# Layer 0's second masks shared between VectorE and GpSimd in both halves, and the written orders up to the second product rearranged

## The chip, the cores and the metric

One NeuronCore of a Trainium2 chip runs the whole program in one launch. The metric is device time in microseconds (us) of one execution. The kernel before takes 360.03 us (median of 3 runs, 359.98 to 360.18).

## The reference, cut to what matters

Four graph layers run one after the other over 2048 nodes with 64 features and one adjacency matrix `adj` (2048 x 2048, int32). After each, x = layernorm(x + layer(x)).

```
layers 0, 2, 3 (graph attention, slope s = 0.2, 0.2, 0.01):
    Wh = x @ W;  e[i,j] = leaky_relu(Wh[i]@a1 + Wh[j]@a2, s)
    att = softmax over j of (e where adj > 0, else very low)
    out = elu(att @ Wh)
layer 1 (Taylor attention):
    h centred and scaled to unit length;  k = h @ w_k;  q = h @ w_q
    a = adj * softmax(k @ q.T / sqrt(8));  a = a / rowsum(a)
    result = a + (a@a)/2 + ((a@a)@(a@a))/6;  out = result @ h
```

The kernel never forms a@a: it multiplies the attention onto h four times ("first product" to "fourth product", each of 2048 x 2048 by 2048 x 64 in two f16 parts).

## The kernel before, in words

**Tiles.** 2048 nodes are 16 tiles of 128 partitions, or 4 groups (g) of 4 tiles. The adjacency lies in SBUF as fp8. It is loaded in 16 **units**: unit u covers half the output nodes (units 0 to 7: groups 0 and 1, units 8 to 15: groups 2 and 3) and two tiles of the input nodes. GpSimd issues the 16 loads first thing (L482), 256 KB each in SBUF.

**Layer 0** uses that exp(leaky_relu(a+b)) is one of two products of factors, chosen by the sign of a+b. For each unit, ScalarE writes signs (`signs_act`, L576, two instructions of 128x1024), VectorE turns them into a first mask (`masks_dve`, L1114: signs AND adj; it waits for the signs and for the load of that unit), and the second mask is adj minus the first one. The second mask is made by VectorE (`second_dve`, L1123) or by GpSimd (`masks_pool`, L462), as the tuple `SECOND_BY_DVE[0]` says: units 0 to 7 on VectorE, 8 to 15 on GpSimd. TensorE multiplies each mask by the values in three bf16 pieces (`unit_pe`, L1669): `unit_pe(pe, 0, (p,), jp)` is output **pair** p (two tiles of output nodes) with unit jp of p's half, 4 matmuls of 195 columns for each of the two masks, 8 in all; 8 pairs x 8 units x 8 = 512 matmuls. Pairs 0 to 3 use units 0 to 7, pairs 4 to 7 units 8 to 15. Three PSUM places serve the pairs in turn: pair p can begin only when pair p-3 has been summed by VectorE (`pair_dve`, L1132, which signals `pair_read`). `rows_dve` (L1146 to L1153) makes h of a group from two pairs, `residual_dve`, `statistics_dve` and `layer_norm_dve` the layer norm; `exp_act` is the exponential of elu.

**Layer 1's preparation.** For each group: `turn_h_pe`, `turned_act`, `keys_pe`, `scaled_keys_dve` and `keys_dve` (split keys in `k_stack`), `stack_pe`, `stack_act` (L662). `length_norm_pool` and `split_rows` are GpSimd's part. When both masks of a unit are done, its adjacency is turned over in place, by ScalarE for odd units (`hide_act`, L658, 1.9 us each) and by VectorE for even ones (`hide_dve`, L1041).

**Layer 1's maxima.** 32 score pairs (`max_pe`, 4 matmuls of 512 columns) are copied by ScalarE (`max_act`, L675) and folded into a running maximum by VectorE (`max_dve`, L971); then per group a join (L980), a turn (`turn_max_pe`), a reduction (L986) and a split (`max_parts`, GpSimd for groups 0 and 1, VectorE for 2 and 3).

**Layer 1's attention.** 32 score pairs again (`pair_scores_pe`), an exponential on ScalarE (`exp_pair_act`, L687), its f16 part by ScalarE for odd pairs (`part_pair_act`, L692) and by VectorE for even ones (L1019), the rest by VectorE (`rest_pair_dve`, L1028), and the first product of it (`first_product_pe`, L1869, 16 matmuls). The maxima and the pairs share three PSUM places; `MIXED` says how many pairs of scores are interleaved with the last maxima. The second to fourth products (L1893) and layers 2 and 3 follow.

**What sets the order.** Every engine runs a queue in program order, and these queues are written out by hand, one call after the other, with semaphore waits inside the helpers. No planner runs at build time. A wait holds everything behind it on its engine.

Of the kernel before, what the change touches and what calls it, by code (L numbers as in the profile page):

```python
# [36 lines left out]
def graph_layers(nc, x_in, xT_in, adj_in, weights_in, out, slopes):  # L37
# [36 lines left out]
    with ExitStack() as ctx:  # L74
# [245 lines left out]
        SECOND_BY_DVE = [tuple(range(8)), (0, 1, 2, 3, 4, 5, 6, 7, 9, 11, 13, 15), (0, 1, 2, 3, 4, 5, 6, 7, 9, 11, 13, 15)]  # L320
# [154 lines left out]
        def _(pool):  # L475
# [13 lines left out]
            split_rows(pool, 0)  # L489
            length_norm_pool(pool, 2)  # L490
            split_rows(pool, 1)
# [206 lines left out]
        MIXED = 2  # L698
# [92 lines left out]
        def _(act):  # L791
# [16 lines left out]
            hide_act(act, 7)  # L808
            hide_act(act, 9)
            turned_act(act, turn_at("h", 0), 0)  # L810
            hide_act(act, 11)
            hide_act(act, 13)
            hide_act(act, 15)
            exp_act(act, 0, 2)
            turned_act(act, turn_at("h", 1), 1)
            stack_act(act, 0)
            turned_act(act, turn_at("h", 2), 2)
            max_act(act, 0)
            stack_act(act, 1)
            max_act(act, 1)  # L820
            exp_act(act, 0, 3)
            for n in range(2, 7):
                max_act(act, n)
            stack_act(act, 2)
            max_act(act, 7)
            max_act(act, 8)
            turned_act(act, turn_at("h", 3), 3)
            for n in range(9, 16):
                max_act(act, n)
# [4 lines left out]
            max_act(act, 28)  # L834
            max_act(act, 29)
            exp_pair_act(act, 0)
            turned_max_act(act, 1)
            exp_pair_act(act, 1)
            max_act(act, 30)
            max_act(act, 31)  # L840
            part_pair_act(act, 1)
            exp_pair_act(act, 2)
            turned_max_act(act, 2)
            exp_pair_act(act, 3)
            exp_pair_act(act, 4)
            part_pair_act(act, 3)
            exp_pair_act(act, 5)
            part_pair_act(act, 5)
            turned_max_act(act, 3)
            for n in range(6, 14, 2):  # L850
# [3 lines left out]
            for n in range(14, 26, 4):  # L854
# [6 lines left out]
            for n in range(26, 32, 2):  # L861
                exp_pair_act(act, n)
                exp_pair_act(act, n + 1)
                part_pair_act(act, n + 1)
# [475 lines left out]
        def _(dve):  # L1340
# [28 lines left out]
            values_in_pieces(dve, 0, 1, 1)  # L1369
            masks_dve(dve, 0, 1, 2)  # L1370
            last_piece(dve, 0, 1)
            second_dve(dve, 0, 1, 2)
            masks_dve(dve, 0, 2, 3)
            values_in_pieces(dve, 0, 2, 1)
            second_dve(dve, 0, 2, 3)
# [4 lines left out]
            second_dve(dve, 0, 3, 4)  # L1380
            later_weights_dve(dve)
            masks_dve(dve, 0, 4, 5)
            hide_dve(dve, 0)
            second_dve(dve, 0, 4, 5)
            bounds_dve(dve)
            masks_dve(dve, 0, 5, 6)
            hide_dve(dve, 2)
            second_dve(dve, 0, 5, 6)
            masks_dve(dve, 0, 6, 7)
            hide_dve(dve, 4)  # L1390
            second_dve(dve, 0, 6, 7)
            masks_dve(dve, 0, 7, 8)
            hide_dve(dve, 6)
            second_dve(dve, 0, 7, 8)
            masks_dve(dve, 0, 8, 9)
# [5 lines left out]
            masks_dve(dve, 0, 10, 12)  # L1401
            pair_dve(dve, 0, 2)
            residual_dve(dve, 0, 0, 0)
            masks_dve(dve, 0, 12, 13)
            hide_dve(dve, 10)
            pair_dve(dve, 0, 3)
            masks_dve(dve, 0, 13, 14)
            rows_dve(dve, 0, 1)
            masks_dve(dve, 0, 14, 15)
            hide_dve(dve, 12)  # L1410
            residual_dve(dve, 0, 1, 0)
            masks_dve(dve, 0, 15, 16)
            hide_dve(dve, 14)
            residual_dve(dve, 0, 0, 1)
            statistics_dve(dve, 0, 0)
            residual_dve(dve, 0, 1, 1)
            layer_norm_dve(dve, 0, 0, 2)
            statistics_dve(dve, 0, 1)
            pair_dve(dve, 0, 4)
            unit_rows_dve(dve, 0)  # L1420
            layer_norm_dve(dve, 0, 0, 3)
            pair_dve(dve, 0, 5)
            scaled_keys_dve(dve, 0)
            rows_dve(dve, 0, 2)
            keys_dve(dve, 0)
            residual_dve(dve, 0, 2, 0)
            layer_norm_dve(dve, 0, 1, 2)
            residual_dve(dve, 0, 2, 1)
            layer_norm_dve(dve, 0, 1, 3)
            statistics_dve(dve, 0, 2)  # L1430
            unit_rows_dve(dve, 1)
            layer_norm_dve(dve, 0, 2, 2)
            scaled_keys_dve(dve, 1)
            keys_dve(dve, 1)
            pair_dve(dve, 0, 6)
            pair_dve(dve, 0, 7)
            scaled_keys_dve(dve, 2)
            rows_dve(dve, 0, 3)
            keys_dve(dve, 2)
            residual_dve(dve, 0, 3, 0)  # L1440
            max_dve(dve, 1)
            residual_dve(dve, 0, 3, 1)
            unit_rows_dve(dve, 2)
# [8 lines left out]
            layer_norm_dve(dve, 0, 2, 3)  # L1452
# [4 lines left out]
            max_dve(dve, 11)  # L1457
            layer_norm_dve(dve, 0, 3, 3)
            for n in range(12, 20):
                max_dve(dve, n)  # L1460
# [12 lines left out]
            lower_max_dve(dve, 1)  # L1473
            max_dve(dve, 27)
            turned_max_dve(dve, 2)
            max_dve(dve, 28)
            lower_max_dve(dve, 2)
            max_dve(dve, 29)
            max_parts(dve, 2, m_step_dve)
            part_pair_dve(dve, 0)  # L1480
            rest_pair_dve(dve, 0)
            max_dve(dve, 30)
            max_dve(dve, 31)
            join_max_dve(dve, 3)
            rest_pair_dve(dve, 1)
            turned_max_dve(dve, 3)
            part_pair_dve(dve, 2)
            lower_max_dve(dve, 3)
            rest_pair_dve(dve, 2)
            max_parts(dve, 3, m_step_dve)  # L1490
            part_pair_dve(dve, 4)
            for n in range(3, 6):
                rest_pair_dve(dve, n)
            for n in range(6, 10, 2):
# [7 lines left out]
            for n in range(12, 20, 4):  # L1502
# [6 lines left out]
            product_sums_dve(dve, 0, 1)  # L1509
            part_pair_dve(dve, 20)  # L1510
            for n in range(19, 22):
                rest_pair_dve(dve, n)
            part_pair_dve(dve, 22)
            product_rows_dve(dve, 0, 1)
            rest_pair_dve(dve, 22)
            part_pair_dve(dve, 24)
            for n in range(23, 26):
                rest_pair_dve(dve, n)
            part_pair_dve(dve, 26)
            product_sums_dve(dve, 0, 2)  # L1520
            rest_pair_dve(dve, 26)
# [384 lines left out]
        def _(pe):  # L1906
# [17 lines left out]
            unit_pe(pe, 0, (1, 0, 2), 0)  # L1924
# [3 lines left out]
            wnorm_pe(pe)  # L1928
            for jp in range(3, 5):
                unit_pe(pe, 0, (2,), jp)  # L1930
            unit_pe(pe, 0, (0, 1), 4)
            unit_pe(pe, 0, (0, 2), 5)
            unit_pe(pe, 0, (0,), 6)
# [159 lines left out]
```

## Time and profile before

| | us |
|---|---|
| time, median of 3 runs | 360.03 |
| time of the profiled execution | 359.99 |
| its span in the trace | 357.8 |
| busy in the span: TensorE, VectorE, ScalarE, GpSimd | 340.2, 277.7, 229.2, 84.5 |
| loads of the adjacency, issue to landing, median | 22.7 |

The span is what the trace covers; 2.2 us of the measured time lie around it. The busy shares are averages over stages with different limits, so they are read stage by stage. A matmul's recorded duration includes its pipeline, so the rate of TensorE is read from runs of matmuls (time from the first start, divided by their number), not from the duration of one.

### The profile page before, as it was taken

To read this page: it belongs to the slowest core of one execution; us is meant where nothing else is said; L and a number is where in the kernel's file an instruction comes from. 1 tells how busy PE (TensorE), PEld (TensorE's weight loads), DVE (VectorE), ACT (ScalarE), POOL (GpSimd) and SP (SyncE) were. 2 spreads that over 40 slices of the span, in tenths; PEclk is the share of its full clock that TensorE was granted. 3 is DMA by queue.
4 is the path that set the end of the run, shared out by engine and by line. 5 is a ranking of instruction groups with operands and counts; after the bars stand their busy time and mean duration, and the time that the engine had idled before them with its cause. 6 is when DMAs were issued, how large, how long until landed. Compare 5 with 4: busy or idle time off the path is not lost.

```text
span 357.8 us, 9800 instructions
## 1 busy us (share of the span) xinstructions
PE 340.2 (95%) x4065; PEld 296.4 (83%) x4065; DVE 277.7 (78%) x677; ACT 229.2 (64%) x286; POOL 84.5 (24%) x106
## 2 busy tenths in 40 slices
PE   8899989989999999999999999999999999999991
PEld 5688989744446677689999999999999999899991
DVE  2997999898999999994533322358979979979995
ACT  3999996599999989760000000027999849899530
POOL 8415457462220000000000000122103433213332
PEclk9999999999999999999999999999999999999997
DMA  8999930000000000000000000000000000000000
GB/s 143 105 150 106 107 31 0 3 1 2 0 3 0 2 2 3 0 4 2 3 2 2 4 2 2 2 4 2 0 3 2 2 3 2 1 2 2 2 31 29
DMA packets 5835, 6.81 MB, mean 19 GB/s; under 512 B 416, under 2 KB 5280, under 8 KB 5792
## 3 DMA queue, kind: packets, MB, share of 16 engines
q0 software_dynamic: 4352, 4.20, 12.7%
q1 hardware_dynamic: 1296, 1.73, 1.5%
q8 instruction: 33, 0.54, 0.6%
q10 hardware_dynamic: 144, 0.26, 0.2%
q14 instruction: 10, 0.08, 0.1%
HBM read 18.24 MB, written 0.52 MB: 52 GB/s over the span
## 4 chain that ended last, share of the span: by engine, by line
PE 40%; DVE 23%; ACT 14%; DMA 9%; issue 7%; POOL 5%; POOLq 0%; ACTq 0%; DVEq 0%
PE psum L1893 23%; DMA adj<-adj_t 9%; ACT prob L576 8%; DVE prob L1028 5%; PE psum L1901 4%; PE psum L1902 4%; PE psum L1869 4%; PE psum L1669 3%; POOL adj L482 3%; DVE prob L1132 2%; DVE prob L1114 2%; DVE y L1171 2%; ACT prob L675 2%; DVE stats L874 1%; DVE prob L1149 1%
## 5 line engine op out<-in xcount | busy, mean ns | idle before, releaser
L1669 PE MATMUL psum<-prob 128*128 128x195 bf16 x1536 | 141.3, 249 | 4.2 <-DVE prob L1132 2.0
L1669 PEld LDWEIGHTS psum<-prob 128*128 128x128 fp8e4 x1536 | 134.4, 96 | 8.0 <-DVE prob L1132 3.2
L576 ACT ACTIVATE prob<-r_row,sd 128x1024 int8<-128x1024 f32 x96 | 101.6, 1141 | 0.2
L1893 PE MATMUL psum<-val,prob 128*128 128x128 f16 x1536 | 87.3, 218 | 0.0
L1893 PEld LDWEIGHTS psum<-val,prob 128*128 128x128 f16 x1536 | 86.6, 97 | 0.1
L528 ACT ACTIVATE xT<-psum 128x256 f32<-128x256 f32 x12 | 4.5, 377 | 81.0 <-PE psum L1567 76.0
L1901 PE MATMUL psum<-adj,hide 128*128 128x512 fp8e4 x128 | 48.6, 379 | 2.0 <-ACT r_row L662 1.4
L1902 PE MATMUL psum<-r_row 72*128 72x512 bf16 (+1 forms) x128 | 48.6, 380 | 0.0
L428 POOL TENSOR_SCALAR v<-mv 128x4 f32<-128x4 f32 (+1 forms) x13 | 5.5, 421 | 167.1 <-DVE mv L881 167.1
L932 DVE TENSOR_REDUCE e<-psum 128x256 f32<-128x512 f32 x12 | 8.3, 691 | 43.6 <-PE psum L1893 43.6
L1114 DVE TENSOR_TENSOR prob<-prob,adj 128x512 int32<-128x512 int32 x48 | 34.0, 713 | 7.9 <-ACT prob L576 4.7
L462 POOL TENSOR_TENSOR prob<-adj,prob 128x512 int32<-128x512 int32 x16 | 22.5, 1408 | 54.6 <-DVE prob L1114 54.6
L1869 PEld LDWEIGHTS psum<-val,prob 128*128 128x128 f16 x512 | 30.4, 97 | 5.0 <-DVE prob L1028 0.9
L1869 PE MATMUL psum<-val,prob 128*128 128x129 f16 x512 | 32.5, 220 | 0.1
L675 ACT ACTIVATE prob<-psum 128x1024 f16<-128x1024 f32 x32 | 30.4, 1034 | 1.5 <-PE psum L1902 1.4
L1901 PEld LDWEIGHTS psum<-adj,hide 128*128 128x128 bf16 x128 | 12.6, 98 | 17.2 <-ACT r_row L662 3.0
L1028 DVE TENSOR_TENSOR prob<-xT,prob 128x1024 f16<-128x1024 f32 x22 | 26.4, 1221 | 0.4 <-ACT prob L692 0.2
L687 ACT ACTIVATE xT<-psum,cst 128x1024 f32<-128x1024 f32 x22 | 24.0, 1111 | 4.0 <-PE psum L1902 2.6
L1132 DVE TENSOR_REDUCE prob<-psum 128x260 f32<-128x780 f32 x24 | 22.5, 959 | 2.1 <-PE psum L1669 2.1
L1123 DVE TENSOR_TENSOR prob<-adj,prob 128x512 int32<-128x512 int32 x32 | 22.9, 714 | 0.2
L971 DVE TENSOR_TENSOR prob<-prob 128x1024 f16<-128x1024 f16 x28 | 19.6, 704 | 2.5 <-ACT prob L675 2.3
L1902 PEld LDWEIGHTS psum<-r_row 72*128 72x128 bf16 (+1 forms) x128 | 12.5, 98 | 10.7
(126 smaller groups left out, 367.2 us busy)
## 6 DMA issues: line engine op xcount, KB each, us to landing
adj<-adj_t POOLq DMA_DIRECT2D x16, 256.0 KB, 22.7
x<-x_rows SPq DMA_DIRECT2D x1, 512.0 KB, 8.1
out_rows<-x SPq DMA_DIRECT2D x3, 128.0 KB, 1.8
wts<-weights SPq DMA_DIRECT2D x1, 278.0 KB, 4.3
xT<-x_turned ACTq DMA_DIRECT2D x1, 256.0 KB, 3.3
xT<-x_turned SPq DMA_DIRECT2D x1, 256.0 KB, 3.5
wts<-weights SPq DMA_DIRECT2D x1, 131.0 KB, 3.1
out_rows<-x SPq DMA_DIRECT2D x2, 64.0 KB, 1.7
```

The lines of the kernel that those rows point to most:

```text
L576: act.activation(signs[:, gs, jt, :], r_row[:, gs, :], ACT.Sign, bias=sd[:, al, jt, 1:2]).then_inc(signs_ready, 1)
L675: act.activation(to, max_pair(n), ACT.Copy, scale=MAX_SCALE).then_inc(max_copied, 1)
L687: act.activation(att_stage[n % 3], pair(n), ACT.Exp, scale=SCORE_SCALE, bias=cst[:, 1:2]).then_inc(exp_done, 1)
L1028: dve.tensor_tensor(to[:, :, 1, :], att_stage[n % 3], to[:, :, 0, :], ALU.subtract).then_inc(pa_ready, 1)
L1114: dve.tensor_tensor(unit(mask_words[0], u), unit(mask_words[0], u), unit(adj_words, u), ALU.bitwise_and).then_inc(mask0_ready, 1)
L1123: dve.tensor_tensor(unit(mask_words[1], u), unit(adj_words, u), unit(mask_words[0], u), ALU.bitwise_xor).then_inc(second_ready, 1)
L1132: dve.tensor_reduce(to, parts, AX_X, ALU.add).then_inc(pair_read, 1)
L1669: last = pe.matmul(pair_sums(n)[:, t, m, :], mask[m][:, g, jt, i * PART:(i + 1) * PART], upper[al][:, jt, m].rearrange("p k f -> p (k f)") ...
L1869: last = pe.matmul(first_sums(q), prob16[:, g, jt, a, q * PART:(q + 1) * PART], val16[:, 1, jt, 0:HALF + 1], start=(jt == 0 and q % 2 == 0 ...
L1893: last = pe.matmul(product_sums(k, q), prob16[:, g, jt, a, q * PART:(q + 1) * PART], val16[:, (n + 1) % 2, jt, 0:HALF], start=(q == 0 and ...
L1901: pe.matmul(to, hide[:, :], adj[:, g, jt, :], start=True, stop=False)
L1902: return pe.matmul(to, qT[0:rows, jt // GT, (jt % GT) * PART:(jt % GT + 1) * PART], kT[0:rows, g, :], start=False, stop=True)
```

## The change

`SECOND_BY_DVE[0]` now gives VectorE ten of layer 0's second masks (units 0, 1, 2, 4, 6, 8, 9, 10, 12, 14) and GpSimd six (3, 5, 7, 11, 13, 15). `MIXED` goes from 2 to 0, so that all maxima come ahead of the first pair of scores. No helper is changed; the other edits reorder calls in the queues of GpSimd, ScalarE, VectorE and TensorE up to the second product. The diff, cut:

```diff
-        SECOND_BY_DVE = [tuple(range(8)), (0, 1, 2, 3, 4, 5, 6, 7, 9, 11, 13, 15), (0, 1, 2, 3, 4, 5, 6, 7, 9, 11, 13, 15)]
+        SECOND_BY_DVE = [(0, 1, 2, 4, 6, 8, 9, 10, 12, 14), (0, 1, 2, 3, 4, 5, 6, 7, 9, 11, 13, 15), (0, 1, 2, 3, 4, 5, 6, 7, 9, 11, 13, 15)]
...
             bounds_pool(pool)
-            masks_pool(pool, 0, 8, 16)
+            masks_pool(pool, 0, 3, 4)
+            masks_pool(pool, 0, 5, 6)
+            masks_pool(pool, 0, 7, 8)
+            masks_pool(pool, 0, 11, 12)
+            masks_pool(pool, 0, 13, 14)
             length_norm_pool(pool, 0)
+            masks_pool(pool, 0, 15, 16)
+            split_rows(pool, 0)
             length_norm_pool(pool, 1)
...
-        MIXED = 2
+        MIXED = 0
...
-            signs_act(act, 0, 1, 5)
+            signs_act(act, 0, 1, 15)
+            exp_act(act, 0, 0)
+            signs_act(act, 0, 15, 16)
             hide_act(act, 1)
-            signs_act(act, 0, 5, 16)
             hide_act(act, 3)
-            exp_act(act, 0, 0)
             hide_act(act, 5)
+            turned_act(act, turn_at("h", 0), 0)
+            hide_act(act, 7)
             exp_act(act, 0, 1)
...
+            for n in range(28, 31):
+                max_act(act, n)
+            turned_max_act(act, 1)
+            max_act(act, 31)
             exp_pair_act(act, 0)
-            turned_max_act(act, 1)
+            turned_max_act(act, 2)
             exp_pair_act(act, 1)
...
             last_piece(dve, 0, 0)
+            values_in_pieces(dve, 0, 1, 1)
             values_in_pieces(dve, 0, 2, 0)
+            last_piece(dve, 0, 1)
+            values_in_pieces(dve, 0, 2, 1)
             values_in_pieces(dve, 0, 3, 0)
...
             last_piece(dve, 0, 2)
             values_in_pieces(dve, 0, 3, 1)
-            masks_dve(dve, 0, 3, 4)
+            later_weights_dve(dve)
             last_piece(dve, 0, 3)
...
+            masks_dve(dve, 0, 1, 2)
+            bounds_dve(dve)
+            second_dve(dve, 0, 1, 2)
+            masks_dve(dve, 0, 2, 4)
+            second_dve(dve, 0, 2, 3)
+            masks_dve(dve, 0, 4, 6)
+            second_dve(dve, 0, 4, 5)
+            masks_dve(dve, 0, 6, 8)
+            second_dve(dve, 0, 6, 7)
             hide_dve(dve, 0)
...
+            masks_dve(dve, 0, 8, 9)
             hide_dve(dve, 2)
...
+            second_dve(dve, 0, 8, 9)
+            masks_dve(dve, 0, 9, 10)
             hide_dve(dve, 4)
...
+            second_dve(dve, 0, 9, 10)
             hide_dve(dve, 6)
...
+            masks_dve(dve, 0, 10, 11)
+            hide_dve(dve, 8)
+            second_dve(dve, 0, 10, 11)
             pair_dve(dve, 0, 0)
-            masks_dve(dve, 0, 9, 10)
             pair_dve(dve, 0, 1)
-            hide_dve(dve, 8)
+            masks_dve(dve, 0, 11, 12)
+            pair_dve(dve, 0, 2)
             rows_dve(dve, 0, 0)
...
+            for n in range(29, 32):
+                max_dve(dve, n)
+            join_max_dve(dve, 3)
             part_pair_dve(dve, 0)
             rest_pair_dve(dve, 0)
...
-            unit_pe(pe, 0, (1, 0, 2), 0)
+            unit_pe(pe, 0, (0, 1, 2), 0)
+            wnorm_pe(pe)
             unit_pe(pe, 0, (0, 2, 1), 1)
             unit_pe(pe, 0, (1, 0, 2), 2)
             unit_pe(pe, 0, (1, 0), 3)
-            wnorm_pe(pe)
...
+            for jp in range(4, 6):
+                unit_pe(pe, 0, (0,), jp)
+            for jp in range(4, 7):
+                unit_pe(pe, 0, (1,), jp)
+            for jp in range(3, 6):
                 unit_pe(pe, 0, (2,), jp)
...
             for jp in range(6, 8):
+                unit_pe(pe, 0, (0,), jp)
+            unit_pe(pe, 0, (1,), 7)
             for jp in range(6, 8):
                 unit_pe(pe, 0, (2,), jp)
+            for jp in range(0, 3):
+                unit_pe(pe, 0, (3,), jp)
+            for jp in range(0, 4):
+                unit_pe(pe, 0, (4,), jp)
...
+            for n in range(29, 32):
+                max_pe(pe, n)
+            turn_max_stack_pe(pe, 1)
             pair_scores_pe(pe, 0)
...
             pair_scores_pe(pe, 1)
...
             turn_max_stack_pe(pe, 2)
             pair_scores_pe(pe, 2)
+            turn_max_pe(pe, 3)
+            pair_scores_pe(pe, 3)
             first_product_pe(pe, 0)
```

In the cut parts, ScalarE's `exp_act(act, 0, 3)` comes after `max_act` 2 and not 1; on TensorE `max_pe(pe, 0)`, `keys_pe(pe, 1)` and `stack_pe(pe, 1)` stand ahead of the end of the unit matmuls; `hide_dve` 10, 12 and 14 stand later, between layer norm and the maxima; and VectorE's list of parts and rests puts the four instructions of max_parts of group 3 ahead of rest 1.

## Rows read from the trace of the kernel before

**Rows 1.** The page, part 2: tenths busy in 40 slices, and TensorE's granted clock.

```profile
PE   8899989989999999999999999999999999999991
DVE  2997999898999999994533322358979979979995
PEclk9999999999999999999999999999999999999997
```

**Rows 2.** Timeline of TensorE, unit stage: start us, length us, instructions, idle before and releaser.

```profile
15.56 5.80 PE L1669 MATMUL psum<-prob 128*128 128x195 bf16 x64 [0.25 <-DVE prob L1101]
...
32.95 7.92 PE L1669 MATMUL psum<-prob 128*128 128x195 bf16 x88 [0.50 <-DVE prob L1132]
```

**Rows 3.** Windows by stage: length, then busy us (instructions) of each engine, clock, DMA.

```profile
14.45:38.85 24.40, 22.84 (x245) 21.17 (x246) 21.44 (x44) 24.40 (x23) 6.75 (x11) 1.00 1.12 123
38.85:66.90 28.05, 26.53 (x294) 25.32 (x293) 26.51 (x87) 22.18 (x21) 17.09 (x16) 1.00 0.34 33
66.90:98.10 31.20, 29.53 (x167) 14.06 (x165) 28.65 (x83) 29.43 (x33) 11.19 (x16) 1.00 0.00 1
98.10:162.60 64.50, 63.80 (x706) 45.36 (x704) 60.92 (x97) 55.36 (x57) 1.81 (x5) 1.00 0.01 2
```

**Rows 4.** Waits of VectorE: line, released by, us in total, times, longest.

```profile
DVE prob L1114 <- DMA adj<-adj_t: 2.9, 5, 0.9
```

**Rows 5.** Timeline of VectorE in the unit stage, same columns.

```profile
14.21 1.28 DVE L1101 TENSOR_TENSOR prob<-psum,prob 128x512 f32<-128x512 f32 x2
...
28.83 0.69 DVE L1114 TENSOR_TENSOR prob<-prob,adj 128x512 int32<-128x512 int32 x1 [0.40 <-DMA adj<-adj_t]
...
31.93 0.96 DVE L1132 TENSOR_REDUCE prob<-psum 128x260 f32<-128x780 f32 x1
33.81 0.69 DVE L1114 TENSOR_TENSOR prob<-prob,adj 128x512 int32<-128x512 int32 x1 [0.91 <-DMA adj<-adj_t]
...
36.52 0.43 DVE L1149 TENSOR_TENSOR prob<-prob 128x260 f32<-128x260 f32 x1
...
38.78 1.36 DVE L1114 TENSOR_TENSOR prob<-prob,adj 128x512 int32<-128x512 int32 x1 [0.56 <-DMA adj<-adj_t]
...
43.75 0.69 DVE L1114 TENSOR_TENSOR prob<-prob,adj 128x512 int32<-128x512 int32 x1 [0.16 <-DMA adj<-adj_t]
...
44.82 1.39 DVE L1149 TENSOR_TENSOR prob<-prob 128x260 f32<-128x260 f32 x1
```

**Rows 6.** Timeline of ScalarE.

```profile
12.23 8.42 ACT L576 ACTIVATE prob<-r_row,sd 128x1024 int8<-128x1024 f32 x8
...
71.20 0.42 ACT L592 ACTIVATE e<-h 128x256 f32<-128x256 f32 x1 [0.27 <-DVE h L1153]
...
87.23 11.03 ACT L675 ACTIVATE prob<-psum 128x1024 f16<-128x1024 f32 x12
98.14 0.61 ACT L680 ACTIVATE r_row<-psum 75x512 bf16<-75x512 bf16 x1
```

**Rows 7.** The first products: one on TensorE, its rest on VectorE, a run of four.

```profile
106.36 1.22 DVE L1028 TENSOR_TENSOR prob<-xT,prob 128x1024 f16<-128x1024 f32 x1
...
108.08 1.07 PE L1869 MATMUL psum<-val,prob 128*128 128x129 f16 x16
...
154.07 4.13 PE L1869 MATMUL psum<-val,prob 128*128 128x129 f16 x64
```

**Rows 8.** Timeline of GpSimd.

```profile
25.45 1.10 POOL L435 TENSOR_TENSOR w_norm<-w_norm,powers 128x2 f32<-128x2 f32 x1 [12.08 <-DVE w_norm L1076]
...
27.02 2.55 POOL L372 TENSOR_SCALAR shift<-shift 128x1 f32<-128x1 f32 x6
...
44.52 1.40 POOL L462 TENSOR_TENSOR prob<-adj,prob 128x512 int32<-128x512 int32 x1 [0.67 <-DVE prob L1114]
```

**Rows 9.** Timeline of TensorE: the same 512-column matmul at the start and later.

```profile
1.04 3.17 PE L1538 MATMUL psum<-dense 128*128 128x512 bf16 x7 [1.04 <-DVE dense L1341]
...
12.54 1.69 PE L1538 MATMUL psum<-dense 128*128 128x512 bf16 x7
```

More of the change, by code:

```diff
@@ L853, in _ @@
                 part_pair_act(act, n + 1)
-            for n in range(14, 26, 4):
+            for n in range(10, 30, 4):
                 exp_pair_act(act, n)
@@ L860, in _ @@
                 part_pair_act(act, n + 3)
[L861 to L864, printed above, removed]
+            exp_pair_act(act, 30)
+            exp_pair_act(act, 31)
+            part_pair_act(act, 31)
             layers_act(act)
@@ L1457, in _ @@
             max_dve(dve, 11)
+            hide_dve(dve, 14)
+            max_dve(dve, 12)
+            layer_norm_dve(dve, 0, 2, 3)
+            max_dve(dve, 13)
+            max_dve(dve, 14)
             layer_norm_dve(dve, 0, 3, 3)
-            for n in range(12, 20):
+            for n in range(15, 20):
                 max_dve(dve, n)
@@ L1501, in _ @@
             product_rows_dve(dve, 0, 0)
-            for n in range(12, 20, 4):
+            part_pair_dve(dve, 12)
+            for n in range(11, 14):
+                rest_pair_dve(dve, n)
+            part_pair_dve(dve, 14)
+            rest_pair_dve(dve, 14)
+            part_pair_dve(dve, 16)
+            for n in range(15, 18):
+                rest_pair_dve(dve, n)
+            part_pair_dve(dve, 18)
+            product_sums_dve(dve, 0, 1)
+            rest_pair_dve(dve, 18)
+            product_rows_dve(dve, 0, 1)
+            for n in range(20, 28, 4):
                 part_pair_dve(dve, n)
@@ L1943, in _ @@
+            for jp in range(0, 2):
+                unit_pe(pe, 0, (5,), jp)
+            for jp in range(3, 8):
+                unit_pe(pe, 0, (3,), jp)
+            unit_pe(pe, 0, (5,), 2)
+            turn_h_pe(pe, 0)
+            unit_pe(pe, 0, (5,), 3)
             for jp in range(4, 8):
-                unit_pe(pe, 0, (3,), jp)
-            for jp in range(0, 5):
+                unit_pe(pe, 0, (4,), jp)
+            keys_pe(pe, 0)
+            for jp in range(4, 8):
                 unit_pe(pe, 0, (5,), jp)
-            unit_pe(pe, 0, (6,), 0)
@@ L1971, in _ @@
+            keys_pe(pe, 1)
+            for jp in range(1, 4):
+                unit_pe(pe, 0, (7,), jp)
+            for jp in range(5, 7):
+                unit_pe(pe, 0, (6,), jp)
+            unit_pe(pe, 0, (7,), 4)
+            stack_pe(pe, 1)
+            unit_pe(pe, 0, (7,), 5)
+            unit_pe(pe, 0, (6,), 7)
+            for jp in range(6, 8):
+                unit_pe(pe, 0, (7,), jp)
+            max_pe(pe, 1)
             turn_h_pe(pe, 2)
-            unit_pe(pe, 0, (7,), 7)
-            max_pe(pe, 0)
+            max_pe(pe, 2)
@@ L1986, in _ @@
                 max_pe(pe, n)
             stack_pe(pe, 3)
-            for n in range(17, 24):
+            for n in range(18, 24):
                 max_pe(pe, n)
@@ L2007, in _ @@
[L2007 removed]
             pair_scores_pe(pe, 4)
[L2009 to L2012 removed]
             turn_max_stack_pe(pe, 3)
[L2014 to L2016 removed]
+            for n in range(5, 9, 2):
+                pair_scores_pe(pe, n)
+                first_product_pe(pe, n - 4)
+                first_product_pe(pe, n - 3)
+                pair_scores_pe(pe, n + 1)
@@ new lines, in _ @@
+            for n in range(9, 11):
+                pair_scores_pe(pe, n)
+                first_product_pe(pe, n - 4)
+            first_product_pe(pe, 7)
+            for n in range(11, 14):
+                pair_scores_pe(pe, n)
+            first_product_pe(pe, 8)
+            pair_scores_pe(pe, 14)
+            first_product_pe(pe, 9)
+            for n in range(10, 13):
+                first_product_pe(pe, n)
+                pair_scores_pe(pe, n + 5)
+            first_product_pe(pe, 13)
@@ L2046, in _ @@
-            first_product_pe(pe, 24)
-            pair_scores_pe(pe, 31)
-            for n in range(25, 29):
+            for n in range(24, 29):
                 first_product_pe(pe, n)
```

232 lines of the change are left out of this document (68 added, 164 removed).

## The prediction

> **What bounds the kernel now.** I read the busy slices first, then windows by stage, then the queues of the stages that the diff touches. TensorE is at eight or nine tenths in every slice but the last, and VectorE at seven to nine from the second to the eighteenth; TensorE's clock is granted in full from the first slice to the last but one [rows 1]. All edits end before the second product at 162.6 us, and from there the order is the same, so the forecast is the shift of that point. Until then four things take turns:
> - 14.45 to 66.9 us, the unit stage. TensorE has 512 unit matmuls, 0.088 us each (88 in 7.92 us, less the last one's tail of 0.16) [rows 2], 45.1 us in 52.4. Its idle time in the two windows is 1.56 and 1.52 us [rows 3], and more is hidden in tails. Behind it stands the load: VectorE's first masks wait five times for a landing, 2.9 us in all [rows 4], namely units 7, 8, 9, 11, 13; four of them are shown, 28.83, 33.81, 38.78 and 43.75 us: one unit every 2.49 us [rows 5]. So unit 10 lands at about 36.2 and unit 12 at 41.2, and no order can have their masks sooner. Signs are no limit (8 instructions in 8.42 us, 2.1 us a unit [rows 6]).
> - 66.9 to 98.1, the maxima: ScalarE is busy 29.43 of 31.20 us [rows 3], a copy every 0.91 us (12 in 11.03 less a tail [rows 6]).
> - 98.1 to 162.6, attention and first product: TensorE 63.80 and VectorE 60.92 of 64.50 us [rows 3]. A first product costs TensorE 0.91 us and each rest VectorE 1.14 us (1.22 less the overlap) [rows 7].
>
> **The start of the unit stage.** A mask, a value or a second mask takes 0.605 us of VectorE (two in 1.28 less a tail) [rows 5]. The new list from 10.52 us is eleven of these until the values of group 3, which then end at 17.25 instead of 15.5. TensorE's very first unit takes pairs (0, 1, 2), and pair 2 waits for all four value sets; after 8 matmuls (14.45 to 15.2) it stands until 17.3, the rest of that step is done by 18.7, and it waits for the later weights (19.3) and for the first mask of unit 1, which now follows all the pieces (20.5). GpSimd's bounds (4.1 us from 25.45 to the end of the last of them [rows 8]) now stand ahead of the second mask of unit 3: released at about 20.8 they end at 24.9, the mask at 26.3 (up to 1.40 us each [rows 8]), and TensorE waits 0.6 us more for it. Walking the queue on, TensorE has done all 24 unit steps of pairs 0, 1 and 2 at about 36.4 us: 192 matmuls.
>
> **Where it then stops.** Its next call is pair 3, whose PSUM place is pair 0's, and pair 0 (complete at about 34.1) is summed by VectorE only behind the second mask of unit 10. VectorE cannot be early there: it idles for units 6 and 7, for 8 (31.3) and for 9 (33.81), then mask 9, hide 4, second 9 and hide 6 end at 35.7, unit 10 lands at 36.2, mask 10, hide 8 and second 10 take 1.6 us, and the sum 0.9 (0.96 with its tail [rows 5]): pair_read at 38.75, TensorE at 38.85. That is a stop of 2.4 us. At 38.85 the kernel before has done 176 + 67 = 243 unit matmuls (67 from the run of 88 that began at 32.95 [rows 2]); the new one has done 192: 51 behind, 4.5 us.
>
> **To the end of the unit stage.** 320 unit matmuls are left, 28.2 us; among them the new order has two turns, two sets of keys, two stacks and maximum 0 (2.9 us), and I count 0.2 + 0.3 + 0.45 us of short waits for centred rows, keys and the turned h of group 1. End at about 70.8 against 66.9. The new one has 1.1 us more done by then (maximum 0 and stack 1 for one turn), so it is 2.8 us late. The kernel before lost about 2.4 us behind 38.85, which the new one mostly avoids: second masks of units 12 and 14 come from VectorE, and the mask of unit 15 is on GpSimd at about 52.0, ahead of TensorE's need.
>
> GpSimd holds VectorE up. Beside its second mask at 44.52 to 45.92 an instruction of 0.43 us took 1.39, and the mask at 38.78 took 1.36 for 0.69, while the sum from PSUM kept its 0.96 [rows 5, 8]. Seven instructions of the kernel before are stretched like this by 4 to 5 us in all. Six masks instead of eight, two of them beside idle time for loads, leave about 2.4 us. So VectorE gains 2.2 and pays 1.2 for its two more masks. In the Trainium skill, the page "GPSIMD Engine Reference", section "Specifications", says that GpSimd's SBUF interfaces are shared with VectorE and contend with its instructions that have two SBUF inputs or run in a two-port mode. The rows agree with that, and by it alone the change would be a gain of the size of the second rival below.
>
> ScalarE gets a new wait: its exponential of group 0 stands behind signs 14 (done 41.4) and needs the rows of group 0, at about 43.3. Behind it are the signs of unit 15 (45.9 instead of 45.3) and all hides. That costs nothing, as unit 15 lands after 46 us anyway. Hides 10, 12 and 14 (0.34 us each) are due only at maxima 10, 12 and 22; nothing waits for them. The DMA issues are all where they were.
>
> **The maxima absorb part.** ScalarE's third exponential waits for the last pair: pair 7 summed at 71.7, unit rows, the rows of group 3 until 73.8, exponential done at 74.2, against 71.6 before [rows 6]. One more copy stands ahead of it now (0.91), so ScalarE is 1.7 us late there and stays full from then on: turned maximum 0 at 99.7 against 98.14 [rows 6]. The 2.8 us have become 1.6.
>
> **The transition.** With `MIXED` 0, part 0 and rest 0 come after all maxima. Maxima 28 to 31 and two turned stacks end on ScalarE at about 104.3 and on VectorE at 105.0; then join, part 0, rest 0, reduction, lowering, max_parts, part 2 and rest 1 add 5.7: rest 1 at 110.7. First product 1 then ends at 111.6, with maxima, pairs 0 to 5 and all stacks done; the kernel before, whose product 1 starts at 108.08 [rows 7], had the same done at 110.1. That is 1.5 late; before loses some 0.3 us in the next products, the new one nothing: 1.2 to 1.3. From there TensorE is the bound in both (nothing over 0.3 us of wait before), VectorE about 0.5 us nearer, and the lists are equal in content.
>
> The sum: + 4.5 (first half of the unit stage) - 1.7 (waits saved in the second) - 1.2 (absorbed by ScalarE's maxima) - 0.3 (transition) = + 1.3 us. The profiled execution took 359.99 us for a span of 357.8, in line with the median of 360.03. So 359.1 and 361.3.
>
> Bounds. The stop at 38.85 is tied to a landing and a fixed list, and I trust it to 0.4 us. What the later stages absorb is not: all of it, and with VectorE's saved contention something on top (-1.0), or none of it and new waits of the size of the longest before (+ 3.5).
>
> **Rivals.**
> 1. All absorbed, 360.2. For it: ScalarE was short of work at 60 to 70 us and the maxima hang on it, so only what passes through the last exponential counts; if the rows of group 3 come 1.5 us sooner than I walk, nothing is left. Against it: ScalarE was full behind 71.6, so no lateness can vanish there. 22%.
> 2. Faster, 359.0. VectorE, not TensorE, decides the second half of the unit stage: 26.51 of 28.05 us busy [rows 3], with 4 to 5 us of its time only waiting for GpSimd. If 2.2 us of that come back for 1.2 of added masks and everything follows VectorE, the end is 1.0 us sooner. It decides if TensorE resumes before about 36 us, that is if pair 0 is summed ahead of unit 10's landing. Against it: the program order forbids just that. 17%.
> 3. Much slower, about 363. TensorE's clock falls. The seven 512-column matmuls took 3.17 us at the start, after no work, and 1.69 later [rows 9]: 1.5 us for a spell at half rate. The new queue has a thin stretch (15.2 to 20.5 us) and a stop of 2.4 us where the kernel before idles 1.7 us at most in any whole window [rows 3]. The first spell would be hidden by the stop at 36.4, the second would add 1.5 to the forecast, and the two-way chain of keys and stacks could add as little again. The Trainium skill's page "TensorE: Matmul & The Clock Gate", section "What's actually happening", says that the throttled state is the default and that activity releases it; by that rule this is the case to fear. 16%.
>
> **How the numbers follow.** The forecast has 45%, with a range of its own of 360.7 to 362.2. A difference below 0.2% (0.7 us) can't be told from none here. Slower: the forecast's 0.45 less 0.03, rival 3's 0.16 and a little of rival 1, 0.60. Same: most of rival 1 with an edge of the forecast and of rival 2, 0.24. Faster: 0.16. Range: 359.0 (rival 2) to 363.5 (rival 3 and a bit); about 2 in 10 lie outside.
>
> **What would show it.** On TensorE an idle time of about 2 us before the first matmul of pair 3, released by VectorE L1132, at 38.8 us; another before pair 2's first matmul until 17.3, released by L1101. The last unit matmul at 70.8, ScalarE's third exponential done at 74.2, turned maximum 0 at 99.7, the first run of L1893 over 1000 matmuls 1.3 us later than at 162.6. VectorE's stretched instructions fewer. I am wrong if pair 0 is summed before 37 us, if unit 10 lands elsewhere than 36.2, or if the maxima take less than 0.91 us of ScalarE each.

## The result: 2.6 us slower, and the profile after

The changed kernel takes 362.58 us (median of 4 runs, 362.19 to 362.92); the kernel before took 360.0 (359.8 to 360.18) beside it. The ratio is 1.0074, with a 95% interval of 1.0061 to 1.0086. A second measurement gave 1.0078 (`after_again`, below). The forecast was 361.3, in a range of 359.0 to 363.5: the direction is right, and the loss is twice what was forecast.

The profiled execution took 362.92 us (span 361.0). Its first unit matmul starts at 13.91 us, against 14.45 before. In the 14 profiles of this case that start lies between 13.9 and 15.2 us, but it isn't passed on. Five of them have the changed kernel's queues up to pair 3: the earliest start, 13.91, has pair 3 at 38.66, and the latest, 14.81, has it at 38.22, since pair 3 hangs on a landing. So I compare points of two kernels on their profiles' own clocks. From the start of turned maximum 0 to the end of the span are 259.7 to 260.0 us in all 14, so the lateness at that point is nearly all of the lateness.

The windows by stage of the kernel after, at the same four cuts as [rows 3] (columns: length, PE, PEld, DVE, ACT and POOL busy with instructions, clock, DMA share, GB/s):

```profile
14.45:38.85 24.40, 20.21 (x193) 18.79 (x191) 19.60 (x38) 24.40 (x25) 8.74 (x11) 0.86 1.12 122
38.85:66.90 28.05, 27.70 (x308) 26.74 (x307) 27.36 (x90) 22.02 (x19) 13.15 (x13) 1.00 0.34 33
66.90:98.10 31.20, 28.91 (x181) 15.88 (x179) 26.70 (x82) 25.97 (x30) 9.52 (x11) 1.00 0.00 1
98.10:162.60 64.50, 63.15 (x669) 43.87 (x667) 62.60 (x101) 58.73 (x60) 3.58 (x10) 1.00 0.01 2
```

By 38.85 us TensorE has issued 193 matmuls where it had issued 245. In the second window it does 308 for 294 and wins some back. In the third, the maxima, ScalarE is busy 25.97 us where it was busy 29.43: this is where the forecast had the lateness shrink.

TensorE's timeline of the unit stage, kernel after (columns as in [rows 2]):

```profile
13.91 0.87 PE L1669 MATMUL psum<-prob 128*128 128x195 bf16 x8 [0.23 <-DVE prob L471]
...
16.85 2.40 PE L1669 MATMUL psum<-prob 128*128 128x195 bf16 x16 [2.08 <-DVE prob L1102]
...
20.13 16.78 PE L1669 MATMUL psum<-prob 128*128 128x195 bf16 x168 [0.37 <-DVE prob L1115]
...
38.66 10.72 PE L1669 MATMUL psum<-prob 128*128 128x195 bf16 x120 [1.74 <-DVE prob L1133]
...
67.76 2.98 PE L1669 MATMUL psum<-prob 128*128 128x195 bf16 x32
```

The first stop ends at 16.85, and the second at 38.66, released by the pair sum as forecast. The runs ahead of it add up to 8 + 16 + 168 = 192 matmuls, the number forecast. The last unit matmul ends at 70.6.

VectorE's timeline, kernel after: the last wait for a landing ahead of that sum, and the sum (two pairs in one group):

```profile
36.09 0.69 DVE L1115 TENSOR_TENSOR prob<-prob,adj 128x512 int32<-128x512 int32 x1 [0.56 <-DMA adj<-adj_t]
...
37.63 1.84 DVE L1133 TENSOR_REDUCE prob<-psum 128x260 f32<-128x780 f32 x2
```

ScalarE's timeline, kernel after, answering [rows 6]: the last exponential, the row copy of stack 3, the maxima's copies behind it, and turned maximum 0:

```profile
73.88 0.41 ACT L597 ACTIVATE e<-h 128x256 f32<-128x256 f32 x1
...
89.19 1.02 ACT L667 ACTIVATE r_row<-psum 75x1024 bf16<-75x1024 bf16 x1 [1.04 <-PE psum L1802]
90.11 11.03 ACT L680 ACTIVATE prob<-psum 128x1024 f16<-128x1024 f32 x12
101.01 0.61 ACT L685 ACTIVATE r_row<-psum 75x512 bf16<-75x512 bf16 x1
```

ScalarE is not full behind the exponential: it stands 1.04 us for stack 3's turned rows. TensorE's timeline of the kernel after shows the other half of this exchange. Its next maximum behind stacks 2 and 3 waits for ScalarE's row copy:

```profile
79.22 0.39 PE L1901 MATMUL psum<-adj,hide 128*128 128x512 fp8e4 x1 [1.11 <-ACT r_row L667]
...
90.26 0.39 PE L1901 MATMUL psum<-adj,hide 128*128 128x512 fp8e4 x1 [1.11 <-ACT r_row L667]
```

Before, these two waits were 1.19 and 0.24 us:

```profile
77.22 0.39 PE L1901 MATMUL psum<-adj,hide 128*128 128x512 fp8e4 x1 [1.19 <-ACT r_row L662]
...
87.39 0.39 PE L1901 MATMUL psum<-adj,hide 128*128 128x512 fp8e4 x1 [0.24 <-ACT r_row L662]
```

So the lateness runs like this:
- At pair 3's start, 38.66 us, TensorE has done 192 unit matmuls where before it had done 241 at that time: 49, or 4.3 us.
- The unit stage ends at 70.6 for 66.9, with 1.1 us more of other work done: 2.6 us late.
- ScalarE ends the last exponential 2.7 us later, with one copy (0.9) more done: 1.8 us late.
- Turned maximum 0 comes at 101.01 for 98.14: 2.9 us late (100.57, so 2.4, in the second profile of the same kernel).
- From there to the end of the first product are 64.7 us, against 64.4: 0.3 us more. Behind it both kernels take 195.2 us to the end of the span.

That makes 3.2 us in the span. The two profiled executions differ by 2.9 us, as 2.2 us lie outside the span before and 1.9 after.

### The profile page after: what moved, and what is told of

Same layout as the page of the kernel before. It is cut to its first block, busy times and chain, and to the rows that moved or that the text cites. A ratio compares the mean times of both kernels' runs of the same rounds, so it can differ in the third digit from the quotient of the medians.

```text
span 361.0 us, 9800 instructions
## 1 busy us (share of the span) xinstructions
PE 340.6 (94%) x4065; PEld 299.0 (83%) x4065; DVE 278.4 (77%) x679; ACT 229.5 (64%) x286; POOL 82.6 (23%) x104
## 4 chain that ended last, share of the span: by engine, by line
PE 44%; DVE 21%; ACT 15%; issue 8%; DMA 7%; POOL 4%; POOLq 0%; ACTq 0%; DVEq 0%
PE psum L1893 22%; ACT prob L581 8%; PE psum L1869 8%; DMA adj<-adj_t 7%; PE psum L1901 5%; PE psum L1902 4%; PE psum L1669 3%; DVE prob L972 2%; DVE prob L1115 2%; DVE prob L1133 2%; POOL adj L482 2%; ACT prob L680 2%; ACT adj L663 2%; DVE y L1172 2%; DVE prob L1147 1%
## 5 line engine op out<-in xcount | busy, mean ns | idle before, releaser
L1669 PEld LDWEIGHTS psum<-prob 128*128 128x128 fp8e4 x1536 | 136.8, 97 | 7.8 <-DVE prob L1133 3.4
L1115 DVE TENSOR_TENSOR prob<-prob,adj 128x512 int32<-128x512 int32 x48 | 33.2, 699 | 9.6 <-ACT prob L581 4.7
L462 POOL TENSOR_TENSOR prob<-adj,prob 128x512 int32<-128x512 int32 x14 | 20.9, 1495 | 57.1 <-DVE prob L1115 57.1
L1124 DVE TENSOR_TENSOR prob<-adj,prob 128x512 int32<-128x512 int32 x34 | 24.2, 713 | 0.2
```

Of the source, the lines that this page charges most:

```text
L1115: dve.tensor_tensor(unit(mask_words[0], u), unit(mask_words[0], u), unit(adj_words, u), ALU.bitwise_and).then_inc(mask0_ready, 1)
L1669: last = pe.matmul(pair_sums(n)[:, t, m, :], mask[m][:, g, jt, i * PART:(i + 1) * PART], upper[al][:, jt, m].rearrange("p k f -> p (k f)") ...
```

## The experiments

Each is an edit of the kernel after, unless it says that it is one of the kernel before. The figure to compare is the median with its ratio to the kernel before of the same job.

**The changed kernel again.** No edit; it gives the base of the next three.

> The changed kernel once more, beside the others on one chip, to have its spread and the place of its first unit matmul, which stood at 13.91 us in its first profile against 14.45 before. Theory and rivals alike: 362.2 to 362.9 us, TensorE stopped 1.7 us before pair 3 and 1.1 us at each of stacks 2 and 3.

362.63 us, 1.0078 [1.0065, 1.0090]. The loss holds. In its profile TensorE's stop before pair 3 is 1.16 us long, not 1.7, and pair 3 starts at 38.23.

**Pair 0 summed earlier.** The stop at 38.7 us was my main term. Taking it away alone:

```diff
             hide_dve(dve, 6)
+            pair_dve(dve, 0, 0)
             masks_dve(dve, 0, 10, 11)
             hide_dve(dve, 8)
             second_dve(dve, 0, 10, 11)
-            pair_dve(dve, 0, 0)
```

> Only edit: VectorE sums pair 0 ahead of the first mask of unit 10 (it idles 0.56 us there for the load) and not behind the second mask of unit 10. Theory (the stop of TensorE before pair 3 is part of the loss and its lateness passes through the last exponential): the stop of 1.74 us goes, the last unit matmul comes 1.6 us sooner, 361.0 us. Rival (the stages behind decide by themselves, stack 3 above all): the unit stage ends sooner, the time stays within 0.3 us of the changed kernel, 362.4.

362.68 us, 1.0079 [1.0065, 1.0092]: nothing gained, and my theory falls. TensorE's timeline of this kernel shows the stop gone and where it came back:

```profile
27.20 20.58 PE L1669 MATMUL psum<-prob 128*128 128x195 bf16 x232 [1.14 <-POOL prob L462]
...
49.19 0.44 PE L1604 MATMUL psum<-ident,h 128*128 128x128 f32 x2 [1.41 <-DVE h L894]
```

232 matmuls run without a break through the place of the stop, and then TensorE stands 1.41 us for the first turn. The turn needs the centred rows of group 0, which VectorE's L894 writes. They stand in VectorE's queue behind the masks of units 10 to 14. This is VectorE in this kernel, and then L894 in the kernel after:

```profile
36.36 0.68 DVE L1115 TENSOR_TENSOR prob<-prob,adj 128x512 int32<-128x512 int32 x1
...
43.54 0.69 DVE L1115 TENSOR_TENSOR prob<-prob,adj 128x512 int32<-128x512 int32 x1 [0.36 <-DMA adj<-adj_t]
...
48.71 0.42 DVE L894 TENSOR_TENSOR h<-y,mv 128x256 f32<-128x256 f32 x1
```

```profile
48.88 0.42 DVE L894 TENSOR_TENSOR h<-y,mv 128x256 f32<-128x256 f32 x1
```

The rows come only 0.17 us sooner. From unit 10's mask, which can't come before its landing, to L894 VectorE is busy 11.82 of 12.35 us, and its one wait for a landing there is the 0.36 us of unit 13. So it is that landing and VectorE's full queue behind it that fix the turn, and the earlier sum only takes the place of VectorE's idle time ahead of unit 10.

This kernel also has the thin start (15 to 20 us) at another clock. Windows of the second profile of the kernel after, and then of this one:

```profile
12.00:20.00 8.00, 5.31 (x35) 3.51 (x34) 7.91 (x18) 8.00 (x8) 1.38 (x2) 0.85 1.12 105
20.00:25.00 5.00, 4.82 (x33) 4.40 (x34) 4.49 (x9) 5.00 (x6) 4.10 (x8) 0.55 1.10 184
```

```profile
12.00:20.00 8.00, 4.89 (x38) 3.36 (x37) 7.91 (x19) 8.00 (x10) 1.37 (x2) 1.00 1.13 106
```

In one execution the granted clock fell to 0.85 and 0.55 in the thin start, in the other it stayed at 1.00 (until 25 us too), and the two executions took 362.44 and 362.72 us. The four of the first measurement say the same: those with a mean clock of 0.987 and 0.985 took 362.92 and 362.48, those with 0.995 and 0.996 took 362.19 and 362.67. The lower clock there is hidden.

**Stack 3 back where it was.** In TensorE's queue of the kernel before, stack 3 follows maximum 16; the change has it behind maximum 17.

```diff
-            for n in range(12, 18):
+            for n in range(12, 17):
                 max_pe(pe, n)
             stack_pe(pe, 3)
-            for n in range(18, 24):
+            for n in range(17, 24):
```

> Only edit: TensorE turns stack 3 between maxima 16 and 17, as the kernel before has it, and not between 17 and 18. Theory (maximum 18 is the first that reads stack 3, so TensorE waits 1.11 us for ScalarE's copy of it and ScalarE idles 1.04 us): both waits fall to about 0.2, and as ScalarE sets the pace of the maxima the time falls by 0.9 us, to 361.7. Rival (VectorE's keys of group 3 are the bound there, or the gain is lost at the maxima's end): within 0.2 us of the changed kernel.

361.55 us, 1.0051 [1.0037, 1.0065]: 1.1 us back of the 2.8 lost in that job. Turned maximum 0 comes at 99.69 us, for 101.01 and 100.57 in the two profiles of the kernel after, and ScalarE's timeline of this kernel shows 0.17 us in place of the 1.04:

```profile
87.87 1.02 ACT L667 ACTIVATE r_row<-psum 75x1024 bf16<-75x1024 bf16 x1 [0.17 <-PE psum L1802]
```

**Both.**

> Both edits together. Theory: they act in different stages and add up, 1.5 + 0.9, so 360.2 us. Rival (they are two views of one lateness): no better than the better one of the two alone, about 361.2.

361.61 us, 1.0052 [1.0040, 1.0065], the time of stack 3 alone and not the 360.2 of the theory. That fits `pair0_early`: the earlier sum by itself is worth nothing.

**TensorE's next entries later.** Both edits, and the turns, keys and stacks of groups 0 and 1 behind two to four more unit steps each, so that what the stop gave way to does not stand at once. Only calls of TensorE's queue move:

```diff
+            unit_pe(pe, 0, (5,), 3)
+            unit_pe(pe, 0, (4,), 4)
             turn_h_pe(pe, 0)
...
+            unit_pe(pe, 0, (4,), 7)
             keys_pe(pe, 0)
...
```

> On top of pair 0 summed early and stack 3 early: TensorE's turns, keys and stacks of groups 0 and 1 stand two to four unit steps later in its queue, so that it never reaches them before their rows are centred; the number of unit matmuls ahead of each pair's end is unchanged. Theory (summing pair 0 early gave nothing because the same lateness came back as a wait of 1.4 us at the turn of group 0, whose rows depend on the landing of unit 13): with both doors open the last unit matmul comes 2.0 us sooner (68.5 us instead of 70.6) and the time is 361.6 - 1.7 = 359.9 us. Rival (VectorE's and ScalarE's chain to keys 1 and the hides decides, wherever TensorE stands): unit stage sooner, time unchanged at 361.6.

360.37 us (11 runs), 1.0010 [1.0002, 1.0019]; another 1.2 us back by the medians, 1.5 by the ratios, as this is another job. Its TensorE and ScalarE timelines:

```profile
27.71 21.98 PE L1669 MATMUL psum<-prob 128*128 128x195 bf16 x248 [1.61 <-POOL prob L462]
...
66.58 2.28 PE L1669 MATMUL psum<-prob 128*128 128x195 bf16 x24
```

```profile
98.47 0.61 ACT L685 ACTIVATE r_row<-psum 75x512 bf16<-75x512 bf16 x1
```

The unit stage ends at 68.7, 1.9 us sooner than in the kernel after, and turned maximum 0 comes at 98.47, 0.3 us later than before.

**The same without the earlier sum.** Was pair 0's sum needed for that, or did the later turns do it alone?

> The changed kernel with stack 3 early and TensorE's turns, keys and stacks of groups 0 and 1 later, but pair 0's sum where the change has it, behind unit 10's second mask. Theory (both edits are needed): the stop of 1.7 us at 38.7 us stays and TensorE, which has nothing more to give up for it, ends the unit stage 1 us later than in the kernel with both edits: 361.4 us, about the time of stack 3 early alone (361.55). Rival (the later turns alone carried the gain, pair 0's sum moved for nothing): 360.4 us, the time of the kernel with all three edits.

361.24 us (10 runs), 1.0044 [1.0025, 1.0062], against 361.55 for stack 3 alone and 360.37 for all three. (Nine of the ten lie between 360.88 and 361.49; the tenth took 363.99 at a mean clock of 0.988, and no trace shows where.) So either edit alone is worth 0.3 us or nothing, and both together 1.2 (1.5 by the ratios).

**The share alone.** The kernel before with nothing but the ten and six shared out, and GpSimd's bounds between its second masks of units 3 and 5 (the cut parts move VectorE's second masks to their new units):

```diff
-            bounds_pool(pool)
-            masks_pool(pool, 0, 8, 16)
+            masks_pool(pool, 0, 3, 4)
+            bounds_pool(pool)
+            masks_pool(pool, 0, 5, 6)
+            masks_pool(pool, 0, 7, 8)
...
```

> The kernel before with nothing but the ten to six share of the second masks: VectorE makes those of units 8, 9, 10, 12 and 14 right behind their first masks, GpSimd those of 3, 5, 7 (the bounds stand behind 3) and 11, 13, 15. Theory (the share itself gives VectorE back some 2.2 us of stretched instructions for 1.2 us of work, and the loss is all in the orders): 359.5 us, between 359.0 and 360.0. Rival (the share itself loses, as VectorE is full from 38 us on and gets 1.2 us more): 361.0.

360.99 us (10 runs), 1.0029 [1.0019, 1.0039]: the theory's 359.5 missed, and the rival's 361.0 was hit, but not by VectorE's added work. The GpSimd and TensorE timelines of this kernel show what it waits for:

```profile
27.09 2.80 POOL L372 TENSOR_SCALAR shift<-shift 128x1 f32<-128x1 f32 x6
29.97 2.57 POOL L462 TENSOR_TENSOR prob<-adj,prob 128x512 int32<-128x512 int32 x2
```

```profile
31.35 23.40 PE L1677 MATMUL psum<-prob 128*128 128x195 bf16 x264 [2.77 <-POOL prob L462]
```

The bounds, which nobody waits for yet, hold unit 5's second mask until 31 us, and TensorE stands 2.77 us for it. Moved behind the second mask of unit 7:

```diff
             masks_pool(pool, 0, 3, 4)
-            bounds_pool(pool)
             masks_pool(pool, 0, 5, 6)
             masks_pool(pool, 0, 7, 8)
+            bounds_pool(pool)
```

> The ten to six share on the kernel before, with GpSimd's bounds behind its second mask of unit 7 and not between those of units 3 and 5. Theory (the share alone lost 1.05 us because TensorE stood 2.77 us for GpSimd's mask of unit 5, which stood behind 4 us of bounds): that wait goes, 359.9 us, no worse than before. Rival (VectorE's added work loses it, wherever TensorE waits): 361.0 as in the run with the share alone.

359.40 us (11 runs), 0.9987 [0.9978, 0.9995]. TensorE's waits for GpSimd and for the first sum are now

```profile
22.88 0.88 PE L1677 MATMUL psum<-prob 128*128 128x195 bf16 x8 [0.87 <-POOL prob L462]
...
30.46 1.93 PE L1677 MATMUL psum<-prob 128*128 128x195 bf16 x20 [0.32 <-POOL prob L462]
...
33.01 12.49 PE L1677 MATMUL psum<-prob 128*128 128x195 bf16 x140 [0.61 <-DVE prob L1137]
```

The place of the bounds is 1.5 us by the two ratios. So the rival's cause is out: sharing the masks out is worth a little (0.4 us), and the new orders around it make the loss. Whether the bounds cost this in the changed kernel too, whose other queues differ, these two kernels don't tell.

**The transition, from both sides.** First the kernel after with the lists of the kernel before from the turned maxima on, and `MIXED` 2:

```diff
-        MIXED = 0
+        MIXED = 2
```

> The changed kernel up to the second group's turned maxima, and from there to the second product the queues of the kernel before on ScalarE, VectorE and TensorE, with 2 pairs mixed among the last maxima. Theory (from turned maximum 0 to the end of the first product the two orders take 64.6 and 64.4 us): 362.4 us, 0.2 better than the changed kernel. Rival (putting all maxima first costs TensorE its waits of 0.63 and 0.44 us): 361.6.

362.48 us, 1.0067 [1.0053, 1.0081]. Then the kernel before with the lists of the kernel after and `MIXED` 0:

> The mirror of the run before it: the kernel before with the changed kernel's queues from there on and no pair mixed in. Theory: 360.2 us, 0.2 more than before. Rival: 360.9.

360.19 us (11 runs), 1.0007 [0.9998, 1.0016]. By these times the transition costs 0.1 to 0.25 us, which can't be told from nothing. The traces do tell it. From the start of turned maximum 0 to the end of the span are 259.7 to 259.8 us in the four profiles with the old lists (before, `share_alone`, `share_bounds_late`, `after_old_tail`) and 259.9 to 260.0 in the ten with the new ones; the means are 259.72 and 259.97. So it costs about 0.25 us.

**The old start in the new kernel.** VectorE's start with values and masks in the order before, `unit_pe` with (1, 0, 2) first, `wnorm_pe` behind unit 3, and the bounds behind GpSimd's second mask of unit 7:

```diff
-            unit_pe(pe, 0, (0, 1, 2), 0)
-            wnorm_pe(pe)
+            unit_pe(pe, 0, (1, 0, 2), 0)
...
             unit_pe(pe, 0, (1, 0), 3)
+            wnorm_pe(pe)
```

> The changed kernel with the start of the unit stage of the kernel before: values, first masks 1 to 3 and seconds in the old order on VectorE, pairs (1, 0, 2) first and the norms behind unit 3 on TensorE, GpSimd's bounds behind its mask of unit 7. VectorE's order from mask 4 on is the changed one. Theory (TensorE stands some 4 us less before 27 us, but pair 0 is summed no sooner than 38.7 us, behind the landing of unit 10): the stop before pair 3 grows to about 5 us and the time stays at 362.5. The low granted clock at the start does the same: it costs nothing here. Rival (the thin start and its clock are what the change loses): 361.0.

363.61 us (4 runs), 1.0104 [1.0089, 1.0119]: the stop grew (to 3.4 us, not 5), but the time went up by 1.0 us against the kernel after, and neither theory had that. TensorE's timeline and the window behind the stop:

```profile
39.54 12.30 PE L1670 MATMUL psum<-prob 128*128 128x195 bf16 x120 [3.41 <-DVE prob L1133]
```

```profile
35.00:45.00 10.00, 6.59 (x58) 6.00 (x57) 8.49 (x16) 7.71 (x9) 1.27 (x1) 0.83 1.11 105
```

The stop is 3.41 us, and the granted clock of the window from 35 to 45 us is 0.83; the same 120 matmuls that took 10.72 us after a stop of 1.74 take 12.30. That is 1.6 us for matmuls of which a part ran at the lower of TensorE's two clocks, 1.2 for 2.4 GHz, with nothing behind them to hide it.

The length of the stop doesn't decide this alone. `after_old_tail` has the queues of the kernel after up to this point, and its profiled execution shows the same fall behind a stop of 1.88 us:

```profile
39.06 12.30 PE L1678 MATMUL psum<-prob 128*128 128x195 bf16 x120 [1.88 <-DVE prob L1138]
```

```profile
35.00:45.00 10.00, 8.12 (x75) 7.51 (x74) 9.32 (x17) 8.43 (x10) 1.40 (x2) 0.83 1.12 106
```

That execution took 363.80 us at a mean clock of 0.989; the other four of the same kernel took 362.24 to 362.67, at 0.984, 0.985 or 0.995. So the fall costs more than 1 us where it comes, and the changed kernel's queues can meet it, though neither of its own two profiles did: stops of 1.74 and 1.16 us, clock 1.00 behind both. In `after_old_start` all four executions have a mean clock of 0.988 or 0.989, which fits the fall in each of them and the 1.0 us that the kernel lost. But mask 10 also waited longer here for its landing (1.40 us, for 0.56), so the clock is the likely cause and not isolated. This is rival 3's second spell. The Trainium skill, "TensorE: Matmul & The Clock Gate", section "What's actually happening", has the throttled state as the default that activity releases; the falls behind these two stops agree with that.

**Orders made anew with what was learned.** Ten and six, the old start, VectorE's queue with pair 0's sum right behind mask 8 and each group's rows ahead of the later masks, TensorE with all of pair 3's units ahead of pairs 4 and 5 and with its turns and stacks behind more unit steps, ScalarE's turned rows and stacks moved to suit, and stack 3 behind maximum 16. VectorE's part:

```diff
+            masks_dve(dve, 0, 8, 9)
+            pair_dve(dve, 0, 0)
+            second_dve(dve, 0, 8, 9)
+            masks_dve(dve, 0, 9, 10)
+            pair_dve(dve, 0, 1)
+            rows_dve(dve, 0, 0)
+            masks_dve(dve, 0, 10, 11)
...
```

> The ten to six share with that old start and with queues written anew from mask 4 to stack 1: pair 0 is summed behind mask 8, the units of pair 3 go ahead of all units from 8 on, rows and layer norm of group 0 come ahead of mask 13, turns, keys and stacks stand where their rows are ready; stack 3 early. Theory (TensorE's place at the end of the unit stage is what is worth anything): last unit matmul 3 us sooner than with the queue unblocked, at 65.5 us, and a time of 358.6. Rival (VectorE is full from 38 us on and sets the pace with its 1.2 us more of masks): 360.0.

358.47 us (6 runs), 0.9964 [0.9952, 0.9977]. It beats both kernels. Its timelines of TensorE and ScalarE:

```profile
25.95 19.52 PE L1671 MATMUL psum<-prob 128*128 128x195 bf16 x220 [0.27 <-POOL prob L462]
...
63.98 1.57 PE L1671 MATMUL psum<-prob 128*128 128x195 bf16 x16
```

```profile
96.53 0.61 ACT L685 ACTIVATE r_row<-psum 75x512 bf16<-75x512 bf16 x1
```

The unit stage ends at 65.4 and turned maximum 0 comes at 96.53, 1.6 us sooner than before; the time falls by 1.3. The new transition, with its 0.25 us, is still in this kernel; the same orders with the old one were not run.

## Why the prediction was half right

- **The start**: the first stop forecast until 17.3 ended at 16.85, though the 16 matmuls behind it took 2.40 us, for 1.58 in a profile where the clock was granted in full. Right, and it cost nothing, as said.
- **Landing and stop**: unit 10 forecast at 36.2 landed at 36.09; pair 3 forecast at 38.85 started at 38.66, with 192 matmuls done. This step is right to 0.2 us, and its term of 4.5 measured 4.3. The stop itself was 1.74 us long and not 2.4 (0.64 to 1.88 in the five profiles with these queues): matmuls at the lower clock, or a wait of 1.1 to 1.6 us for GpSimd's second mask, stood ahead of it in place of the 0.6 us forecast.
- **Second half of the unit stage**: the last unit matmul forecast at 70.8 ended at 70.6; 1.7 us were to be won back, and 1.7 were (4.3 to 2.6). What was to give part of it, VectorE stretched less beside GpSimd, is not in the trace: of the single VectorE instructions between 20 and 71 us, seven were over 0.4 us longer than the shortest of their form before, 5.1 us in all, and six are after, 4.7 us. The saving is 0.5 us and not 2.2.
- **The last exponential** (the prediction's third): forecast done at 74.2, done at 74.29.
- **The maxima absorb 1.2**: this is the step that failed, and the larger of two terms that were wrong. Up to the last exponential ScalarE was as late as forecast, 1.8 us. "ScalarE [...] stays full from then on" was false: turned maximum 0 came at 101.01 and not 99.7, so 2.6 us of lateness became 2.9 and not 1.6. I counted copies and never compared the place of stack 3 in TensorE's queue. It is one maximum later, and ScalarE's row copy for it then finds nothing to copy for 1.04 us, where before it went without a wait; `stack3_early` shows that this is worth 1.1 us.
- **The transition, - 0.3**: it measured + 0.3 in the two profiles, and about + 0.25 over all fourteen. A term 0.6 us off, with the wrong sign. With the 1.3 us of turned maximum 0 that makes 1.9; the profiled execution came out 1.6 above the forecast (362.92 for 361.3), as 0.3 us less lies outside its span, and the median 1.3 above.
- **The cause I named**: the prediction gave the stop of 2.4 us at pair 3 as what makes the kernel late. The times in it were right, the reading was not. Without the stop the kernel is as slow (`pair0_early`), because the turn of group 0 and its successors hang on the landing of unit 10, as the stop did, and on VectorE's full queue behind it. Only with the next entries later as well is it worth 1.2 to 1.5 us.
- **The rivals**: "all absorbed" and "faster" are out; `share_bounds_late` shows that a gain from the share is there (0.4 us), so the second rival's sign was possible. There, by the same count, five stretched instructions make 3.4 us, 1.8 less than before, for 1.2 us of added masks; that fits its mechanism and doesn't isolate it. Rival 3's second spell exists, in `after_old_start` and in one execution of `after_old_tail`; it isn't in the two profiles of the kernel after, so it doesn't explain the 2.6 us.

Of the 2.6 us (2.8 in the second measurement), 1.1 is stack 3, 1.2 to 1.5 the queues of the unit stage, and 0.25 the transition, which is most of what `queue_unblocked` is still above the kernel before (0.4). What stays open is how the part of the unit stage divides: `pair0_early` and the later turns were measured, the place of the bounds in the changed kernel was not by itself.

## To carry to other kernels

In strict queues a wait taken away shows the next entry whose data hang on the same source, here a landing and the full queue of VectorE behind it; take the successors with it, or expect nothing. When an order is rewritten, compare for every entry the place of its first consumer on the other engines, however small the entry: one small turned copy, one place later in a list of 32 maxima, was 1.1 us of 2.6, and 4 us of work that nobody waited for, put ahead of a mask, was 1.5. And that an engine was full before doesn't say that it stays full: walk its new queue to the point where the two lists agree again. Last, before the start of a stage is subtracted from points of two profiles, find out from several profiles whether a shifted start is passed on; here a landing takes it up.

## What the runs showed of the hardware

- Stops of TensorE of 3.41 and 1.88 us in dense work were each followed by a granted clock of 0.83 in the window from 35 to 45 us, and the 120 matmuls behind them took 12.30 us. Stops of 1.74 and 1.16 us were followed by 1.00 and 10.72 us. I had not expected a stop this short to cost 1.6 us more than its own length.
- The thin start of the changed kernel got 0.85 and 0.55 in one profile, 1.00 in another of nearly the same kernel, and the mean clock of the changed kernel itself was 0.985 or 0.987 in two executions and 0.995 or 0.996 in two. The grant is not a function of the program alone, and a loss of clock in one profile is to be looked for in a second.
